# Normalising batch element by batch element between the layers of an eight-core attention stack

## The chip, the cores and the metric

The kernel runs on the eight cores of one Trainium2 chip. Each core takes two of the sixteen batch elements and all of the weights; the cores don't talk to each other. The metric is the device time of the slowest core, in microseconds (us): 335.14 before the change, the median of three runs (334.13 to 335.73).

A core has five engines that run side by side and meet at semaphores: TensorE (matmuls), VectorE, ScalarE, GpSimd and SyncE, which issues the DMAs. The profile calls them PE, DVE, ACT, POOL and SP.

## What is computed

Four layers follow one another on x (16 x 128 x 256), all with the same context.

```python
x = _L0_xattn_ref(x, ctx_2048, ...)     # 16 heads of 8, no normalisation
x = _L1_xattn_ref(x, ctx_2048, ...)     # layer norm, 16 heads of 16, then layer norm and an MLP
x = _L2_xattn_ref(x, ctx_2048, ...)     # twice: layer norm, 16 heads of 128; then layer norm and an MLP
x = _L3_xattn_ref(x, ctx_2048, ...)     # 32 query heads on 8 key heads, then a layer norm

def _layer_norm(x, scale, offset):
    mu = jnp.mean(x, axis=-1, keepdims=True)
    var = jnp.var(x, axis=-1, keepdims=True)
    return (x - mu) * jax.lax.rsqrt(var + LN_EPS) * scale + offset

x = res + _cross_attention(h, xf_1, ...)
h = _layer_norm(x, ln2_scale, ln2_offset)
```

Five times, then, the result of one stage is added to x and x is normalised before the next stage can begin. These five places are what the change is about.

## The kernel before

X holds a core's two batch elements as rows: 128 tokens on the partitions, element b in columns X[:, b]. The stages stand one behind another as phases, each a block of five instruction streams, written out by hand: `layer0_phase`, `heads_phase` (the first attention), `mlp_phase` "m1", `wide_phase` (two layers of 16 heads of 128), `mlp_phase` "m2" and `grouped_heads_phase`. A phase ends at a barrier of all engines. Ahead of its end each phase already does the start of the next one, which comes to it as an object of callbacks, `following`: `following.dve(dve, "statistics")` lets VectorE take the statistics of the next norm, and so on.

`TokenNorm` does a norm in eight steps, engine by engine. VectorE adds the stage's sum to X, then takes statistics of each element (`dve_gather`, L875) and their mean and variance (`dve_aggregate`, L886). GpSimd adds epsilon (L892) and raises to -0.5 (L895) for both elements in one instruction each, `pool_rstd`; "root" is these two. VectorE normalises the two elements (`dve_normalise_row`, L903), TensorE turns them so that features stand on the partitions (`pe_turn_tile`, L909; tile k has half the features of both elements), ScalarE and VectorE apply scale and offset ("affine", L913, L917, L2212, L2217) to one tile each, and ScalarE and VectorE split the result into a rounded part and the rest ("round", L921, L924). The matmuls take three products of rounded parts and rests (`mm3`, L44).

While such a chain runs, TensorE multiplies the identity by itself: `keep_busy(pe, bank, ident, n)` (L52), n products whose result nobody reads.

Layer 0 is different in that it goes by a table of steps. It also makes keys and values for the wide layers, in units 0 to 23 (`KeyValues`): ScalarE rounds a unit's weights (`act_hi`, L209), GpSimd takes the rest (`pool_lo`, L220) and, at each odd unit, the difference of two rows, kv_vb (L226); TensorE sums the unit (`pe_sum`), and VectorE or ScalarE sets it (L260, L250). `following_uses` says at which step TensorE computes the next phase's key stacks k0 to k3, turns t0 and t1, and query stacks q0 and q1. GpSimd's stream there is a loop over the units, with "root" ahead of unit `ROOT_BEFORE` = 22.

The wide phase sums its output projection of 16 heads, both elements side by side, in one bank, psO, adds it to X when the last head is in (L2431), and goes on with statistics of both elements. The MLP does the same with psO (L2078, L2040).

## Time and profile before

| | us |
|---|---|
| median of three runs | 335.14 |
| the profiled execution's own time | 335.39 |
| its span on the slowest core, core 2 | 333.2 |
| spans of the eight cores | 327.7 to 333.2 |
| TensorE busy, slowest core | 292.3 (88%) |
| VectorE busy | 175.0 (53%) |
| ScalarE busy | 182.1 (55%) |
| GpSimd busy | 171.0 (51%) |

The profile is one execution, taken by the hardware on every core. The span runs from the first to the last instruction of a core. TensorE's busy time counts its identity products too, so its share doesn't say how much of its work is wanted. The granted clock is the share of TensorE's full clock that it got: 1.0 is the upper of its two levels (2.4 GHz), 0.5 the lower. The view in order of time, from which most rows below are, gives for each group of instructions its start and its length in us, the engine, the line of the kernel, the operation and its tiles; in square brackets at the end stands how long the engine was idle ahead of it, and what it waited for.

### The profile page before, as it was taken

To read this page: it belongs to the slowest core of one execution; us is meant where nothing else is said; L and a number is where in the kernel's file an instruction comes from. 1 tells how busy PE (TensorE), PEld (TensorE's weight loads), DVE (VectorE), ACT (ScalarE), POOL (GpSimd) and SP (SyncE) were. 2 spreads that over 40 slices of the span, in tenths; PEclk is the share of its full clock that TensorE was granted. 3 is DMA by queue.
4 is the path that set the end of the run, shared out by engine and by line. 5 is a ranking of instruction groups with operands and counts; after the bars stand their busy time and mean duration, and the time that the engine had idled before them with its cause. 6 is when DMAs were issued, how large, how long until landed. Compare 5 with 4: busy or idle time off the path is not lost. (4 is left out here: it accounts for less than half of the span.)

```text
span 333.2 us, 7924 instructions; the slowest of 8 cores (327.7 to 333.2 us)
## 1 busy us (share of the span) xinstructions
PE 292.3 (88%) x2398; PEld 259.7 (78%) x2398; DVE 175.0 (53%) x360; ACT 182.1 (55%) x428; POOL 171.0 (51%) x176
## 2 busy tenths in 40 slices
PE   4889998898979999899889999889998889899792
PEld 3777876676868989788689998779997779887561
DVE  1669776643454642524355554555553441489915
ACT  3547557555534556445268887168768256326330
POOL 3143549854622997610258776258746526047601
PEclk9979999799979999999799999999999999999998
DMA  4764755555560323340560431023231240000000
GB/s 108 236 137 99 137 119 111 147 138 106 120 158 18 94 88 154 126 133 6 167 193 3 127 128 66 0 65 128 65 129 20 107 145 2 0 0 2 3 0 31
DMA packets 14535, 30.12 MB, mean 90 GB/s; under 512 B 2720, under 2 KB 9248, under 8 KB 13984
## 3 DMA queue, kind: packets, MB, share of 16 engines
q1 hardware_dynamic: 14496, 29.63, 32.3%
q8 instruction: 21, 0.34, 0.4%
q14 instruction: 18, 0.15, 0.2%
HBM read 29.36 MB, written 0.26 MB: 89 GB/s over the span
## 5 line engine op out<-in xcount | busy, mean ns | idle before, releaser
L2331 POOL TENSOR_TENSOR l_probs<-l_probs,l_rden 128x256 f32<-128x256 f32 x32 | 19.6, 613 | 25.3 <-DVE l_rden L2425 24.9
L2366 ACT ACTIVATE l_probs<-l_psS,l_peak 128x129 f32<-128x129 f32 x64 | 23.1, 368 | 17.2 <-DVE l_peak L2405 17.2
L553 ACT ACTIVATE l_probs<-l_psT 128x1024 f32<-128x1024 f32 x16 | 16.4, 1024 | 17.0 <-PE l_psT L796 17.0
L2200 POOL TENSOR_TENSOR l_w_odd<-stage,l_w_odd 128x512 fp32r<-128x512 f32 x16 | 20.5, 1278 | 5.9 <-ACT l_w_odd L2196 5.8
L2405 DVE TENSOR_REDUCE l_peak<-l_psS 128x2 f32<-128x258 f32 x32 | 13.6, 426 | 18.6 <-PE l_psS L2490 18.4
L2414 DVE TENSOR_SCALAR l_q_t<-l_psW,l_bq 128x256 f32<-128x256 f32 x32 | 15.5, 484 | 12.7 <-PE l_psW L44 10.1
L220 POOL TENSOR_TENSOR kv_w_odd<-stage,kv_w_odd 128x512 fp32r<-128x512 f32 x11 | 14.1, 1284 | 14.6 <-ACT kv_w_odd L209 14.6
L2504 PE MATMUL l_psA<-l_probsT,kv_v 128*128 128x128 f32 x128 | 19.9, 278 | 1.6 <-ACT l_probsT L2375 1.4
L44 PE MATMUL l_psW<-hT,w_shared 128*128 128x256 f32 x132 | 20.7, 295 | 0.4 <-DVE hT L1594 0.3
L1653 POOL TENSOR_TENSOR l_s_sb<-l_s_sb,l_peak 128x1024 f32<-128x1024 f32 (+1 forms) x8 | 14.3, 1791 | 11.1 <-DVE l_peak L1744 11.1
L2490 PE MATMUL l_psS<-kv_k,l_q_t 128*128 128x129 f32 x128 | 19.9, 277 | 0.1
L649 DVE TENSOR_REDUCE l_peak<-l_psS 128x4 f32<-128x1024 f32 x16 | 19.4, 1214 | 0.8 <-PE l_psS L780 0.8
L2420 DVE SCALAR_TENSOR_TENSOR l_attT<-l_psA,l_cols,l_attT 128x256 fp32r<-128x256 f32 x32 | 15.3, 478 | 7.9 <-ACT l_attT L2359 7.9
L2504 PEld LDWEIGHTS l_psA<-l_probsT,kv_v 128*128 128x128 f32 x128 | 17.0, 191 | 2.6 <-issue 2.6
L2490 PEld LDWEIGHTS l_psS<-kv_k,l_q_t 128*128 128x128 f32 x128 | 17.3, 193 | 0.8 <-issue 0.4
L44 PEld LDWEIGHTS l_psW<-hT,w_shared 128*128 128x128 f32 x132 | 16.9, 189 | 1.2 <-issue 0.7
L220 POOL TENSOR_TENSOR hT<-stage,hT 128x512 fp32r<-128x512 f32 x8 | 10.3, 1287 | 12.7 <-ACT hT L209 12.7
L2078 PE MATMUL m_psO<-stage,m_y 128*128 128x256 f32 x64 | 15.9, 379 | 0.0
L2359 ACT ACTIVATE l_attT<-l_psA,l_cols 128x256 fp32r<-128x256 f32 x32 | 15.1, 471 | 1.4 <-PE l_psA L2504 1.4
L44 PE MATMUL l_psW<-hT,l_w_odd 128*128 128x256 f32 x96 | 15.3, 295 | 0.4 <-POOL l_w_odd L2200 0.4
L2200 POOL TENSOR_TENSOR w_shared<-stage,w_shared 128x512 fp32r<-128x512 f32 x12 | 15.4, 1282 | 0.4 <-ACT w_shared L2196 0.4
L44 PE MATMUL l_psO<-w_shared,l_attT 128*128 128x256 f32 x96 | 15.3, 295 | 0.0
(291 smaller groups left out, 820.8 us busy)
## 6 DMA issues: line engine op xcount, KB each, us to landing
stage<-in_l_kv SPq DMA_DIRECT2D x16, 512.0 KB, 4.5
stage<-in_l_qo SPq DMA_DIRECT2D x16, 512.0 KB, 4.2
kv_rows<-in_l_vrows SPq DMA_DIRECT2D x32, 128.0 KB, 4.8
stage<-in_m_w SPq DMA_DIRECT2D x4, 1024.0 KB, 5.0
stage<-in_l_w SPq DMA_DIRECT2D x2, 512.0 KB, 5.8
stage<-in_l_w SPq DMA_DIRECT2D x2, 256.0 KB, 4.8
l_rows<-in_l_rows SPq DMA_DIRECT2D x1, 384.0 KB, 4.1
kv_v<-in_l_w SPq DMA_DIRECT2D x1, 320.0 KB, 3.4
```

The source lines that it names most:

```text
L44: ins = pe.matmul(out, lhs(a), rhs(b), start=first and n == 0, stop=last and n == len(terms) - 1)
L220: pool.tensor_tensor(self.w(n, 1), self.raw(n), self.w(n, 0).bitcast(F32), ALU.subtract).then_inc(self.s_lo, 1)
L553: act.activation(probs[:, m:m + 2], psT[:, :, :].rearrange("p h (k q) -> p h k q", k=LB), ACT.Exp, scale=SCALE).then_inc(expd, 1)
L649: dve.tensor_reduce(peak[:, n % 2, 2 * half:2 * half + 2].rearrange("p h q -> p (h q)"), psS[:, :, :].rearrange("p h (q k) -> p (h q) k", ...
L2078: ins = pe.matmul(psO[:, b * D:(b + 1) * D], y[:, n, b * P:(b + 1) * P], w_raw[:, c:c + D], start=n == 0 and b == 0, stop=n == FT - 1 and ...
L2200: return eng.tensor_tensor(half_of(weight(j % 2, 1, part, 0, PART), half), raw_part(j, part, half), half_of(weight(j % 2, 0, part, 0, PART ...
L2331: pool.tensor_tensor(p, p, rden[:, h % 2].rearrange("p (b a) -> p b a", a=1) .to_broadcast([P, GROUP, P]), ALU.mult).then_inc(normed, 1)
L2366: ins = act.activation(probs[:, h % 2, b], psS[h % 2][:, b, 0:KEYS], ACT.Exp, bias=peak[:, h % 2, b:b + 1], accum_out=den[:, h % 2, b:b + 1])
L2414: dve.tensor_scalar(q_t[:, h % (LEAD + 1)], psum("q", h)[:, 0:TOK], SCALE, bq[:, layer, m:m + 1], ALU.mult, ALU.add)\
L2420: dve.scalar_tensor_tensor(attT[:, 1, c % QH], psA[c % 2][:, 0:TOK], col(c, C_EV), attT[:, 0, c % QH].bitcast(F32), ALU.add, ALU.subtract) ...
L2490: ins = pe.matmul(psS[h % 2][:, b, 0:KEYS], q_t[:, h % (LEAD + 1), b * P:(b + 1) * P], kv.k[:, h, b], start=True, stop=True)
L2504: ins = pe.matmul(psA[c % 2][:, b * P:(b + 1) * P], kv.v[:, c // H, b, c % H * P:(c % H + 1) * P], probsT[:, c % 2, b * P:(b + 1) * P], st ...
```

## The change

The norm goes element by element. `dve_sum_row` adds one element, takes its statistics and its mean and variance, and only then the other element follows; `pool_rstd_rows` takes one root for each element; `pe_turn_rows` turns both halves of element 0, multiplies identities, and then turns both halves of element 1. The MLP m1 and the wide phase let element 0's sum be complete first: the last matmuls are those of element 1, and the elements get banks of their own. In the wide phase the sums of the last three heads (`LATE`) go to the score banks, psE, and the sums of the heads before them are added to X ahead of them, in one instruction. There are fewer identity products ahead of the turns (5 to 2, 9 to 4), and some between them.

Layer 0's exit keeps one root for both elements. There GpSimd's stream changes: the root goes between the rest of unit 21's weights and its kv_vb; GpSimd then waits for both normalised rows, and ahead of its last kv_vb for the rounding. The query stacks q0 and q1 go one step earlier, each ahead of the unit of its step.

```diff
-    def pool_lo(self, pool, n):
+    def pool_lo(self, pool, n, between=None):
 
         pool.wait_ge(self.s_hi, n + 1)
         pool.tensor_tensor(self.w(n, 1), self.raw(n), self.w(n, 0).bitcast(F32), ALU.subtract).then_inc(self.s_lo, 1)
+        if between:
+            between()
         if n % 2:
...
-    following_uses = {OUT - 9: "k0", OUT - 5: "k1", OUT + 3: "k2", OUT + 7: "k3", OUT + 4: "t0", OUT + 5: "t1", OUT + 9: "q0",
-                      OUT + 10: "q1"}
+    following_uses = {OUT - 9: "k0", OUT - 5: "k1", OUT + 3: "k2", OUT + 7: "k3", OUT + 4: "t0", OUT + 5: "t1", OUT + 8: "q0",
+                      OUT + 9: "q1"}
...
+            following.pool(pool, "power")
+
+            def root():
+                following.pool(pool, "root")
+                following.pool(pool, "normalised")
+
+            def rounded():
+                following.pool(pool, "rounded")
+
             for n in range(kv.EARLY):
-                if n == ROOT_BEFORE:
-                    following.pool(pool, "root")
-                kv.pool_lo(pool, n)
+                kv.pool_lo(pool, n, {ROOT_BEFORE - 1: root, kv.EARLY - 1: rounded}.get(n))
...
+    def dve_aggregate_row(self, dve, g, b):
+        dve.wait_ge(self.s_gathered, g * GROUP + b + 1)
+        dve.sem_inc(self.s_gate, 1)
+        dve.bn_aggr(self.mean_var[:, b], self.stats[:, b]).then_inc(self.s_aggregated, 1)
...
+    def dve_sum_row(self, dve, g, b, out, ps, x, added):
+
+        dve.tensor_tensor(out, ps, x, ALU.add).then_inc(added, 1)
+        dve.wait_ge(added, b + 1)
+        dve.bn_stats(self.stats[:, b], out).then_inc(self.s_gathered, 1)
+        self.dve_aggregate_row(dve, g, b)
...
+    def pool_rstd_rows(self, pool, g):
+        for b in range(GROUP):
+            pool.wait_ge(self.s_aggregated, g * GROUP + b + 1)
...
+            pool.tensor_scalar(self.shifted[:, b:b + 1], self.mean_var[:, b, 1:2], self.eps, 1.0, ALU.add, ALU.mult)\
+                .then_inc(self.s_shift, 1)
+            pool.wait_ge(self.s_shift, g * GROUP + b + 1)
+            pool.tensor_tensor(self.rstd[:, b:b + 1], self.shifted[:, b:b + 1], self.power[:, b:b + 1], ALU.pow)\
+                .then_inc(self.s_rooted, 1)
...
+    def pe_turn_rows(self, pe, g, ps, ident, busy, n):
+
+
+        for b in range(GROUP):
+            if b:
+                keep_busy(pe, busy, ident, n)
+            pe.wait_ge(self.s_normed, g * GROUP + b + 1)
+            for k in range(KT):
+                ins = pe.transpose(ps[k][:, b * P:(b + 1) * P], self.xn[:, b, k * P:(k + 1) * P], ident[:, :])
+                if b == GROUP - 1:
+                    ins.then_inc(self.s_turned, 1)
...
+            elif what == "power":
+                ln.pool_setup(pool)
+            elif what == "normalised":
+                pool.wait_ge(ln.s_normed, GROUP)
+            elif what == "rounded":
+                pool.wait_ge(ln.s_lo, KT)
...
-            keep_busy(pe, psX[0], ident, 5)
-            for k in range(KT):
-                following.pe(pe, f"t{k}", psN[k])
+            keep_busy(pe, psX[0], ident, 2)
+            following.pe(pe, "tiles", psN, psX[0], 2)
...
+    LAST_ROWS = 2 if name == "m1" else 0
...
+                both = [(n, b) for b in range(GROUP)]
+                late = [(m, 1) for m in range(FT - LAST_ROWS, FT)]
+                for m, b in both if n < FT - LAST_ROWS else [(n, 0)] + (late if n == FT - 1 else []):
...
-                keep_busy(pe, psH[0], ident, 9)
+                keep_busy(pe, psH[0], ident, 4)
...
+                following.pe(pe, "tiles", psW, psH[0], 3)
...
+    LATE = 3
+    PARTLY = END - LATE + 1
...
+                layer = tail(s, PARTLY)
+                if layer is not None:
+                    dve.wait_ge(x_biased, layer + 1)
+                    dve.wait_ge(headed, (layer + 1) * H - LATE)
...
+                    for n, b in {H - 2: [(m, 0)], H - 1: [(m, 0), (m - 1, 1), (m, 1)]}.get(m, [(m, 0), (m, 1)]):
...
-                    keep_busy(pe, psO, ident, 9)
...
+                    keep_busy(pe, psO, ident, 4)
+                    if r < LAYERS:
+                        ln.pe_turn_rows(pe, r, [bank("l", r * KT + k) for k in range(KT)], ident, psO, 3)
+                    else:
+                        following.pe(pe, "tiles", [bank("next", k) for k in range(KT)], psO, 3)
```

The order of the instructions, at three places.

GpSimd at the end of layer 0, before (hT, kv_w_odd and l_xcs are slots for the units' weights):

```order
L220 TENSOR_TENSOR hT<-stage,hT 128x512
L220 TENSOR_TENSOR kv_w_odd<-stage,kv_w_odd 128x512
L226 TENSOR_TENSOR kv_vb<-kv_rows 128x256
L872 MEMSET l_ln_power 128x2
L892 TENSOR_SCALAR l_ln_shifted<-l_ln_mean_var 128x2
L895 TENSOR_TENSOR l_ln_rstd<-l_ln_shifted,l_ln_power 128x2
L220 TENSOR_TENSOR l_xcs<-stage,l_xcs 128x512 x2
L226 TENSOR_TENSOR kv_vb<-kv_rows 128x256
L389 UNCONDITIONAL_BRANCH
```

and with the change:

```order
L220 TENSOR_TENSOR hT<-stage,hT 128x512
L220 TENSOR_TENSOR kv_w_odd<-stage,kv_w_odd 128x512
L906 TENSOR_SCALAR l_ln_shifted<-l_ln_mean_var 128x2
L909 TENSOR_TENSOR l_ln_rstd<-l_ln_shifted,l_ln_power 128x2
L228 TENSOR_TENSOR kv_vb<-kv_rows 128x256
L220 TENSOR_TENSOR l_xcs<-stage,l_xcs 128x512 x2
L228 TENSOR_TENSOR kv_vb<-kv_rows 128x256
L391 UNCONDITIONAL_BRANCH
```

The root (its shift and its power) moved ahead of unit 21's kv_vb, and the memset left this place. The two new waits stand behind the root and ahead of the last kv_vb.

VectorE at the end of the first wide layer, before (l_attT is a head's rounding, X the addition of psO):

```order
L2425 RECIPROCAL l_rden<-l_den 128x2
L2420 SCALAR_TENSOR_TENSOR l_attT<-l_psA,l_cols,l_attT 128x256 x3
L2431 TENSOR_TENSOR X<-l_psO,X 128x512
L875 BN_STATS l_ln_stats<-X 128x6 x2
L886 BN_AGGR l_ln_mean_var<-l_ln_stats 128x2 x2
L903 TENSOR_SCALAR xn<-X,l_ln_mean_var,l_ln_rstd 128x256 x2
L2217 TENSOR_SCALAR full<-l_psW,l_cols 128x256
```

and with the change:

```order
L2469 SCALAR_TENSOR_TENSOR l_attT<-l_psA,l_cols,l_attT 128x256 x2
L2480 TENSOR_TENSOR X<-l_psO,X 128x512
L2469 SCALAR_TENSOR_TENSOR l_attT<-l_psA,l_cols,l_attT 128x256
L897 TENSOR_TENSOR X<-l_psS,X 128x256
L899 BN_STATS l_ln_stats<-X 128x6
L889 BN_AGGR l_ln_mean_var<-l_ln_stats 128x2
L897 TENSOR_TENSOR X<-l_psS,X 128x256
L899 BN_STATS l_ln_stats<-X 128x6
L889 BN_AGGR l_ln_mean_var<-l_ln_stats 128x2
L928 TENSOR_SCALAR xn<-X,l_ln_mean_var,l_ln_rstd 128x256 x2
```

One addition of 512 columns moved ahead of the last head's rounding; behind it each element has its own addition, statistics and aggregate.

TensorE at the end of the first attention, before (kv_w is a unit of keys and values, l_psS and l_psT lend their banks to the turns of xn):

```order
L1409 MATMUL l_psS<-w_shared,l_attT 128x256 x2
L44 MATMUL l_psW<-cT,kv_w_odd 128x256 x12
L44 MATMUL l_psO<-l_kv_w,cT 128x256 x12
L52 MATMUL l_psS<-ident 128x128 x5
L909 MATMUL l_psT<-ident,xn 128x128 x2
L909 MATMUL l_psS<-ident,xn 128x128 x2
L52 MATMUL l_psS<-ident 128x128 x3
```

and with the change:

```order
L44 MATMUL l_psO<-l_kv_w,cT 128x256 x12
L52 MATMUL l_psS<-ident 128x128 x2
L945 MATMUL l_psT<-ident,xn 128x128
L945 MATMUL l_psS<-ident,xn 128x128
L52 MATMUL l_psS<-ident 128x128 x2
L945 MATMUL l_psT<-ident,xn 128x128
L945 MATMUL l_psS<-ident,xn 128x128
L52 MATMUL l_psS<-ident 128x128 x3
```

Five identity products became two, and two more now stand between element 0's turns and element 1's.

## Rows read from the trace of the kernel before

**Rows 1.** Spans and mean granted TensorE clocks of all cores.

```profile
core 0: 328.4 us, clock 0.993
...
core 2: 333.2 us, clock 0.975
```

**Rows 2.** Stretch view, core 2: length, engines' busy time, then granted clock, DMA.

```profile
96.00:98.00 2.00, 2.00 (x11) 2.00 (x11) 0.81 (x3) 0.09 (x1) 0.00 (x0) 0.50 0.66 188
```

**Rows 3.** Exit A in order of time, core 2: start us, us, engine, line, operation.

```profile
88.04 0.46 DVE L886 BATCH_NORM_AGGREGATE l_ln_mean_var<-l_ln_stats 128x2 f32<-128x6 f32 x2
...
88.47 0.73 POOL L226 TENSOR_TENSOR kv_vb<-kv_rows 128x256 f32<-128x256 f32 x1
...
89.41 0.20 POOL L892 TENSOR_SCALAR l_ln_shifted<-l_ln_mean_var 128x2 f32<-128x2 f32 x1 [0.17 <-POOL l_ln_power L872]
...
89.75 0.71 POOL L895 TENSOR_TENSOR l_ln_rstd<-l_ln_shifted,l_ln_power 128x2 f32<-128x2 f32 x1
...
90.13 1.59 PE L44 MATMUL l_psS<-cT,hT 128*128 128x256 f32 x12
...
90.43 2.57 POOL L220 TENSOR_TENSOR l_xcs<-stage,l_xcs 128x512 fp32r<-128x512 f32 x2
90.57 2.58 DVE L903 TENSOR_SCALAR xn<-X,l_ln_mean_var,l_ln_rstd 128x256 f32<-128x256 f32 x2 [2.07 <-POOL l_ln_rstd L895]
...
93.67 0.47 DVE L1105 SCALAR_TENSOR_TENSOR l_k_t<-l_psW,l_cols,l_k_t 128x256 fp32r<-128x256 f32 x1
...
94.39 0.42 PE L909 MATMUL l_psW<-ident,xn 128*128 128x128 f32 x2 [0.80 <-DVE l_k_t L1105]
...
94.86 2.81 PE L44 MATMUL l_psS<-kv_w_odd,cT 128*128 128x256 f32 x12
...
103.69 0.68 DVE L260 TENSOR_TENSOR kv_v<-l_psS,kv_vb 128x512 f32<-128x512 f32 x1
```

**Rows 4.** Exit A in order of time, core 0.

```profile
88.36 1.60 PE L44 MATMUL l_psS<-cT,hT 128*128 128x256 f32 x12
...
93.16 1.67 PE L44 MATMUL l_psS<-kv_w_odd,cT 128*128 128x256 f32 x12
...
100.49 0.68 DVE L260 TENSOR_TENSOR kv_v<-l_psS,kv_vb 128x512 f32<-128x512 f32 x1
```

**Rows 5.** Exit D in order of time, core 2.

```profile
206.68 2.56 PE L44 MATMUL l_psO<-l_w_odd,l_attT 128*128 128x256 f32 x18
...
207.65 0.48 DVE L2420 SCALAR_TENSOR_TENSOR l_attT<-l_psA,l_cols,l_attT 128x256 fp32r<-128x256 f32 x1 [0.71 <-ACT l_attT L2359]
...
212.72 0.74 DVE L903 TENSOR_SCALAR xn<-X,l_ln_mean_var,l_ln_rstd 128x256 f32<-128x256 f32 x2 [1.45 <-POOL l_ln_rstd L895]
...
214.45 0.54 DVE L2217 TENSOR_SCALAR full<-l_psW,l_cols 128x256 f32<-128x256 f32 x1 [1.00 <-PE l_psW L909]
```

**Rows 6.** Exit C in order of time, core 2.

```profile
154.08 2.75 PE L2078 MATMUL m_psO<-stage,m_y 128*128 128x256 f32 x12
...
156.94 0.69 DVE L2040 TENSOR_TENSOR X<-m_psO,m_xb 128x512 f32<-128x512 f32 x1 [2.39 <-PE m_psO L2078]
...
160.33 0.74 DVE L903 TENSOR_SCALAR xn<-X,l_ln_mean_var,l_ln_rstd 128x256 f32<-128x256 f32 x2 [1.47 <-POOL l_ln_rstd L895]
...
161.88 0.54 DVE L2217 TENSOR_SCALAR full<-m_psW,l_cols 128x256 f32<-128x256 f32 x1 [0.81 <-PE m_psW L909]
```

**Rows 7.** Exit B in order of time, core 2.

```profile
139.73 1.28 PE L52 MATMUL l_psS<-ident 128*128 128x128 f32 x10
...
140.68 0.73 DVE L903 TENSOR_SCALAR xn<-X,m_ln_mean_var,m_ln_rstd 128x256 f32<-128x256 f32 x2
```

**Rows 8.** End of the last layer in order of time, core 2.

```profile
326.56 0.42 DVE L1762 TENSOR_TENSOR l_xb<-l_psS,l_xb 128x256 f32<-128x256 f32 x1 [0.81 <-PE l_psS L1880]
...
329.38 0.29 POOL L1680 TENSOR_SCALAR l_y_shifted<-l_y_mean_var 128x1 f32<-128x1 f32 x1 [0.34 <-DVE l_y_mean_var L1767]
329.82 0.62 POOL L1682 TENSOR_TENSOR l_y_root<-l_y_shifted,l_y_power 128x1 f32<-128x1 f32 x1
```

More of the change, by code:

```diff
@@ L1291, in _ @@
                 dve.wait_ge(outp, b + 1)
-                dve.tensor_tensor(x(b), psX[b][:, 0:D], xb[:, b], ALU.add).then_inc(added, 1)
-            dve.wait_ge(added, GROUP)
-            following.dve(dve, "statistics")
+                following.dve(dve, "sum", (b, x(b), psX[b][:, 0:D], xb[:, b], added))
             for n in kv_at[END]:
@@ L1933, in dve_opens @@
         def dve_opens(dve, what, ps=None):
-            if what == "statistics":
-                ln.dve_statistics(dve, 0, x)
+            if what == "sum":
+                b, out, bank, before, added = ps
+                ln.dve_sum_row(dve, 0, b, out, bank, before, added)
             elif what == "normalise":
@@ L1968, in mlp_phase @@
         psW = [t.bank(f"psW{i}") for i in range(2)] if wide_next else None
-        psO = t.bank("psO")
+        psO = [t.bank(f"psO{b}") for b in range(GROUP)] if wide_next else [t.bank("psO")]
+        psO = psO if wide_next else [psO[0][:, b * D:(b + 1) * D] for b in range(GROUP)]
         psN = None if wide_next else [t.bank(f"psN{i}") for i in range(KT + 1)]
@@ L1981, in _ @@
                 stage.load(sp, ahead, 0)
-                sp.wait_ge(outp, 1)
+                sp.wait_ge(outp, GROUP)
                 stage.load(sp, ahead, 1)
@@ L2038, in _ @@
             dve.wait_ge(x_biased, GROUP)
-            dve.wait_ge(outp, 1)
-            dve.tensor_tensor(X[:, :, :], psO[:, :].rearrange("p (b d) -> p b d", b=GROUP), xb[:, :, :],
-                              ALU.add).then_inc(added, 1)
+            for b in range(GROUP):
+                dve.wait_ge(outp, b + 1 if wide_next else GROUP)
+                bank = psO[b][:, 0:D]
+                if wide_next:
+                    following.dve(dve, "sum", (b, x(b), bank, xb[:, b], added))
+                else:
+                    dve.tensor_tensor(x(b), bank, xb[:, b], ALU.add).then_inc(added, 1)
             if wide_next:
-                dve.wait_ge(added, 1)
-                following.dve(dve, "statistics")
                 dve.wait_ge(ln.s_turned, KT)
@@ L2095, in _ @@
                 following.pe(pe, "values", None, psN[KT])
-            pe.wait_ge(added, 1)
+            pe.wait_ge(added, GROUP)
             if wide_next:
-                keep_busy(pe, psH[0], ident, 9)
+                keep_busy(pe, psH[0], ident, 4)
                 for k in range(KT):
                     pe.wait_ge(ln.s_affine[k], 1)
-                for k in range(KT):
-                    following.pe(pe, f"t{k}", psW[k])
+                following.pe(pe, "tiles", psW, psH[0], 3)
                 keep_busy(pe, psH[0], ident, 3)
@@ L2233, in dve_opens @@
         def dve_opens(dve, what, n=None):
-            if what == "statistics":
-                ln.dve_statistics(dve, 0, x)
+            if what == "sum":
+                b, out, bank, before, added = n
+                ln.dve_sum_row(dve, 0, b, out, bank, before, added)
             elif what == "normalise":
@@ L2436, in _ @@
                     r = layer + 1
-                    dve.wait_ge(added, r)
                     if r < LAYERS:
-                        ln.dve_statistics(dve, r, x)
                         ln.dve_normalise(dve, r, x)
                     else:
-                        following.dve(dve, "statistics")
                         dve.wait_ge(ln.s_turned, LAYERS * KT)
@@ L2536, in _ @@
                     keep_busy(pe, psT, ident, 4)
-                    pe.wait_ge(added, r)
-                    keep_busy(pe, psO, ident, 9)
-                    for k in range(KT):
-                        if r < LAYERS:
-                            ln.pe_turn_tile(pe, r, k, bank("l", r * KT + k), ident)
-                        else:
-                            following.pe(pe, f"t{k}", bank("next", k))
+                    if r < LAYERS:
+                        pe.wait_ge(added, r * GROUP)
+                    else:
+                        pe.wait_ge(summed_last, GROUP)
+                    keep_busy(pe, psO, ident, 4)
+                    if r < LAYERS:
+                        ln.pe_turn_rows(pe, r, [bank("l", r * KT + k) for k in range(KT)], ident, psO, 3)
+                    else:
+                        following.pe(pe, "tiles", [bank("next", k) for k in range(KT)], psO, 3)
                     keep_busy(pe, psO, ident, 2)
```

76 lines of the change are left out of this document (40 added, 36 removed).

## The prediction

> **What bounds the kernel.** I read first the spans and clocks of the cores [rows 1]: the time is that of the slowest core, core 2, and core 0, which runs the same program, is 4.8 us shorter at a higher mean clock. So two things cost time: the chain that all cores share, and stretches in which TensorE's granted clock is at its lower level (0.5, 1.2 GHz). One of those on core 2 is shown in the stretch view [rows 2]. I then read the order of time at the five places where a layer's result is normalised for the next. They are the only places the change touches, and each is a serial chain: the engines take turns, and TensorE waits or multiplies identities. Call them exit A (layer 0 into the first attention), B (attention into the first MLP), C (that MLP into the wide layers), D (wide layer 0 into 1) and E (wide layer 1 into the second MLP). Durations are those of core 2's profiled execution, whose own time is 335.39 us (span 333.2); that is 0.25 above the median, 335.14.
>
> **Exit A, GpSimd held back.** VectorE's two row normalisations take 2.58 us here and 0.74 at D [rows 3, 5]. The difference is GpSimd: its two splits of stage into l_xcs (2.57 us for two) run from 90.43, and the rows end with them. Also the root stands behind a kv_vb subtraction of 0.73 and a memset, although the aggregates are ready at 88.50 (88.04 + 0.46). Now the root goes ahead of kv_vb, GpSimd waits until both rows are normalised, and only then does kv_vb and the two splits.
>
> Step by step: the shift, which now starts at 89.41 and 0.34 ahead of the root, can start some 0.3 after 88.50; the root then runs 89.15 to 89.85; the rows, at 0.74 for two, 89.96 to 90.7. Before they ended at 93.15, so 2.45 earlier. Behind them on VectorE stand a kv_v addition (0.68) and the rounding of the third key stack (0.47), which now end at 91.9; TensorE's second pair of turns comes 0.25 after that (before: 94.14 to 94.39), at about 92.1, and key-value unit 21 at about 92.5, where it began at 94.86 [rows 3]. TensorE is in unit 20 until 91.72 and turns the first pair at once, so the idle stretch of almost 3 us that it had there goes. On core 2 unit 21 took 2.81 us for 12 matmuls, the lower clock; core 0, with the higher clock, took 1.67 [rows 4]. From the start of unit 21 to the last kv_v addition core 0 needs 100.49 - 93.16 = 7.33 us. The work after the change is the same five blocks in another order, with the first query stack ahead of unit 22. That stack needs the rounded rows: TensorE is ready for it at about 94.8, the rounding ends at about 95, so 0.2 is added. So the last addition comes at 92.5 + 7.53 = 100.0 against 103.69 on core 2: **-3.65**. On core 0 unit 20 ends at 89.96, 1.76 ahead of core 2, so the addition comes at 98.3 against 100.49: -2.2. I take -3.65, as the slowest core is one that lost its clock here; the bounds are -2.2 (it still does) and -3.75.
>
> What is queued behind the new waits on GpSimd: the first holds kv_vb and the splits of units 22 and 23, which end at about 94.2 instead of 93.0. TensorE now wants unit 22 after 95, so that is covered by about 3 us; without cover it would cost 1.2. SP's last loads of keys and values wait for these same instructions and go out up to 2.5 us later; what they bring is used in the next phase. The second wait holds one kv_vb until the rounding is done, which is wanted only by the last kv_v addition. The memset moves to where GpSimd waits for weights: nothing.
>
> **Exit C, row by row.** The down projection now ends with four matmuls that belong to batch element 1 alone: 12 take 2.75 [rows 6], so element 0's sum is complete 0.92 earlier and its addition starts at 156.02 instead of 156.94. What the chain addition, statistics, aggregate, then the next element, costs in this very form stands in the last layer [rows 8]: from the first addition to the end of the second element's root 330.44 - 326.56 = 3.88 us. So the second root ends at 159.90, the second row is normalised by 160.42, where it ended at 161.07: -0.65. Turning both halves of element 1 last, with element 0 already done, brings VectorE's affine one turn of 0.12 closer to the row: 0.69 behind instead of 0.81 (161.07 to 161.88). Together **-0.75**.
>
> **Exits D and E.** Eighteen matmuls end the projection, 0.142 each from 206.68 [rows 5]. The change runs nine, then needs the last head's rounding, which ends at 208.13; 0.2 later three finish element 0, at 208.76, and six element 1. Nothing is lost by ending at 209.6: element 1's sum is wanted only after element 0's addition, statistics and aggregate. The partial addition of 0.69 fits the 0.71 that VectorE waits for ScalarE ahead of that rounding [rows 5]. Addition at 208.86 (0.1 behind, as in C), second root at 212.74, second row ending at 213.26 instead of 213.46; then the affine 0.69 later, 213.95 instead of 214.45: **-0.5** in each, E repeating D.
>
> **Exit B.** The rows there start at 140.68 [rows 7] behind a kv_v addition on VectorE that waits for TensorE's last unit. The roots, which end some 0.45 later in this form, stay under it, so the rows don't move. But two identity products now stand between element 0's turns and element 1's: ten matmuls, five products, took 1.28 [rows 7], so two take 0.5, and element 1 is ready after 0.2. With the other half following, **+0.35**.
>
> At the exit of the second MLP one addition of 512 columns, 0.69 as in C, becomes two of 0.42 [rows 6, 8]; TensorE is then in the value projection, which hides it, and uncovered it costs 0.15. The identity products that are dropped (nine to four plus three) cost and give nothing on the path, as TensorE waits there.
>
> **Sum:** -3.65 - 0.75 - 0.5 - 0.5 + 0.35 = -5.05, so 335.39 becomes 330.3, and against the median **330.1 us**, 1.5% less.
>
> **A rule that speaks against the row form.** In the last layer the second element's shift takes 0.29 us while VectorE works on the other row [rows 8]; that is within the 3.88. The Trainium skill, "SBUF — State Buffer", section "Who interferes with whom", says that VectorE in its two-port modes and GpSimd take one port pair as an exclusive lock and whichever issues second fully blocks. By that rule, which the 2.58 us of exit A bear out, row 0's normalisation would also hold up GpSimd's shift for row 1. By it the sum loses at most one normalisation, half of 0.74, in C, D and E each: 331.2.
>
> **Rivals.**
> - *The low clock stays on the slowest core at A*, or moves there: A gives -2.2, so 331.6. For it: it appears on core 2 and not on core 0 with the same program. Against: the idle that precedes it goes. 0.17.
> - *Both stretches go*: core 2 has another after C, eight matmuls and the next blocks, worth about what A's is, 3.65 - 2.2 = 1.5: 328.6. 0.15.
> - *The holding does nothing*: the rows of A are slow for another reason. Then only the row form is left, -1.4: 333.7. Against: rows ending with GpSimd's instructions, on core 0 too. 0.07.
> - *The row form gives nothing* in C to E, as in B, because identity products or VectorE's own order hold element 1: -3.65 + 0.35, so 331.8. 0.06.
> - *Slower: the shortened runs of identity products let the clock fall* at B, D and E, on the slowest core, where they are now all at the upper level, and A keeps its stretch. Each costs about 1.5. The other terms are then -3.6, so from three new stretches on the kernel is slower, 336.0, and with a fourth in C's place beside the old, 337.5. Against: TensorE's waits between the products are under a microsecond. 0.05. The Trainium skill, "TensorE: Matmul & The Clock Gate", part 1, says that the lower level is the default and activity releases it; by it dropping products speaks for this rival, and the trace agrees in so far as the stretch at A follows a TensorE that idled.
>
> **Numbers.** About 0.5% can be told from no change. The forecast has 0.50. Below 333.5 (faster) lie it, the first two rivals and the fourth: 0.88. Within 0.5%: the third and part of the last, 0.09. Slower: 0.03. The range reaches from both clocks gone, with 0.3 for the spread of the runs, to the second bound of A with the row form at nothing (335.14 - 2.2 + 0.35 = 333.3): 328.3 to 333.3.
>
> **What would show it.** In the profile after: the two normalisations of A near 0.41 each, root before kv_vb, unit 21 at the upper clock and about 2.4 us after the end of unit 20's turns at most; the first addition in C 0.9 and in D 0.5 ahead of the end of the projection; the affine of D some 4.9 to 5.1 us after that addition; at B the turns of element 1 half a microsecond behind those of element 0. Normalisations over 1 us at A, or a second root that ends over 4.3 us behind the first addition, or a new stretch at clock 0.5 after B, D or E, would make it wrong.

## The result, and the profile after

The changed kernel takes 330.21 us, median of four runs (329.41 to 331.51), against 335.44 (334.13 to 336.47) for the kernel before on the same chip: ratio 0.985, 95% interval 0.981 to 0.988. In a later group of runs it took 330.73 (six runs) at a ratio of 0.981 (0.977 to 0.985). Forecast were 330.1 us and a faster kernel. In some groups of runs below, single executions, of the kernel before too, ran several per cent long on part of the cores, so there only the profiled execution is used, and kernels are compared by stretches.

The profiled execution takes 329.77 us. Its slowest core is another one than before [rows 1]:

```profile
core 1: 328.2 us, clock 0.985
core 2: 326.2 us, clock 0.991
```

**How the stretches are worked out.** A core's span also holds layer 0, which the change leaves as it was ahead of exit A but for a memset, and A starts anywhere from 84.4 to 91.1 us in the profiles of this study. So I cut every core's order of time at the same instructions: A runs from the start of layer 0's last pair of aggregates to the start of the last kv_v addition; A' on to B's first addition; B on to VectorE's affine; C from ScalarE's last gelu to VectorE's affine; D and E from the last head's reciprocal to VectorE's affine; the others lie between. "To the end" is from A's start to the end of the last instruction that the view in order of time lists for the core. Medians over the eight cores, in us:

| kernel | A | A' | B | B to C | C | C to D | D | D to E | E | rest | to the end |
|---|---|---|---|---|---|---|---|---|---|---|---|
| before | 14.73 | 33.07 | 5.47 | 12.14 | 7.53 | 40.44 | 10.58 | 41.50 | 10.65 | 64.92 | 241.74 |
| before, second profile | 14.16 | 33.06 | 5.47 | 12.14 | 7.53 | 40.43 | 10.58 | 41.50 | 10.66 | 64.92 | 240.92 |
| after | 11.59 | 33.23 | 5.67 | 12.22 | 6.72 | 40.45 | 10.10 | 41.80 | 10.46 | 64.99 | 237.26 |
| after, second profile | 11.61 | 33.22 | 5.67 | 12.21 | 6.72 | 40.47 | 10.09 | 41.77 | 10.46 | 64.97 | 237.30 |
| exit A alone | 11.58 | 33.23 | 5.47 | 12.14 | 7.53 | 40.42 | 10.58 | 41.50 | 10.65 | 64.92 | 238.05 |
| row form alone | 14.15 | 33.06 | 5.67 | 12.50 | 6.72 | 40.42 | 10.09 | 41.76 | 10.46 | 64.98 | 239.91 |
| after, no hold | 12.52 | 33.23 | 5.67 | 12.21 | 6.72 | 40.45 | 10.09 | 41.77 | 10.46 | 64.98 | 238.14 |
| after, late root | 11.67 | 33.24 | 5.67 | 12.21 | 6.72 | 40.44 | 10.10 | 41.77 | 10.46 | 64.97 | 237.29 |
| after, late queries | 11.76 | 33.06 | 5.67 | 12.22 | 6.72 | 40.43 | 10.09 | 41.77 | 10.45 | 64.98 | 237.22 |
| after, turns by tile | 11.61 | 33.22 | 5.67 | 12.06 | 6.86 | 40.47 | 10.24 | 41.62 | 10.60 | 64.89 | 237.24 |
| one product at A's end | 11.61 | 32.78 | 5.34 | 12.11 | 6.72 | 40.45 | 10.09 | 41.77 | 10.45 | 64.96 | 236.30 |
| four products at A's end | 11.61 | 32.79 | 5.33 | 12.21 | 6.72 | 40.44 | 10.09 | 41.78 | 10.46 | 64.97 | 236.45 |

Where TensorE has the same clock, a stretch mostly repeats within 0.1 us from core to core and chip to chip; single cores take 0.3 to 1.1 us longer in B to C, C to D, D to E or the rest, which the medians leave out. The kernels other than before and after are those of the experiments below. 14.13 at A is the kernel before with the upper clock, 15.20 to 15.65 with a stretch at the lower. The exits are then read in the order of time, as in [rows 3 to 7]. Exit A with the change, core 2:

```profile
86.74 0.46 DVE L889 BATCH_NORM_AGGREGATE l_ln_mean_var<-l_ln_stats 128x2 f32<-128x6 f32 x2
87.51 0.19 POOL L906 TENSOR_SCALAR l_ln_shifted<-l_ln_mean_var 128x2 f32<-128x2 f32 x1 [0.31 <-DVE l_ln_mean_var L889]
87.85 0.71 POOL L909 TENSOR_TENSOR l_ln_rstd<-l_ln_shifted,l_ln_power 128x2 f32<-128x2 f32 x1
88.67 0.74 DVE L928 TENSOR_SCALAR xn<-X,l_ln_mean_var,l_ln_rstd 128x256 f32<-128x256 f32 x2 [1.47 <-POOL l_ln_rstd L909]
88.86 1.61 PE L44 MATMUL l_psS<-cT,hT 128*128 128x256 f32 x12
89.68 0.75 POOL L228 TENSOR_TENSOR kv_vb<-kv_rows 128x256 f32<-128x256 f32 x1 [1.11 <-DVE xn L928]
90.31 0.77 PE L934 MATMUL l_psW<-ident,xn 128*128 128x128 f32 x4
91.12 1.66 PE L44 MATMUL l_psS<-kv_w_odd,cT 128*128 128x256 f32 x12
...
97.97 1.50 PE L52 MATMUL l_psT<-ident 128*128 128x128 f32 x12
98.31 0.69 DVE L262 TENSOR_TENSOR kv_v<-l_psS,kv_vb 128x512 f32<-128x512 f32 x1 [0.23 <-PE l_psS L44]
99.72 0.33 SPq L1209 DMA_DIRECT2D l_rows<-in_l_rows  x1
...
100.02 1.11 PE L1357 MATMUL l_psS<-l_k_t,l_q_early 32*128 32x128 f32 x16 [0.55 <-PEq L391]
```

The two normalisations take 0.74 where they took 2.58 [rows 3], the root stands ahead of kv_vb, and TensorE goes from unit 20 (ending 90.47) into the turns and unit 21 without a gap of note. Unit 21 starts 4.38 behind the aggregate's start; it was 6.82. The line at 97.97 is what limits the exit now: identity products end at 99.47, half a microsecond behind the last kv_v addition (99.00), and SP, first of the next phase, starts 0.25 behind them. The stretch view of the same core has the upper clock where [rows 2] had 0.50:

```profile
94.00:96.00 2.00, 2.00 (x20) 2.00 (x19) 1.12 (x3) 0.75 (x2) 0.55 (x1) 1.00 0.98 156
96.00:98.00 2.00, 2.00 (x20) 2.00 (x19) 0.40 (x1) 1.40 (x3) 0.00 (x0) 1.00 0.68 222
```

Exit C and exit D with the change, core 2, in order of time; a row's xn stands ahead of the turns of that row:

```profile
149.19 2.75 PE L2124 MATMUL m_psO<-stage,m_y 128*128 128x256 f32 x12
151.19 0.42 DVE L897 TENSOR_TENSOR X<-m_psO,m_xb 128x256 f32<-128x256 f32 x1 [1.52 <-PE m_psO L2124]
...
156.18 0.54 DVE L2264 TENSOR_SCALAR full<-m_psW,l_cols 128x256 f32<-128x256 f32 x1 [0.67 <-PE m_psW L945]
...
199.47 1.31 PE L44 MATMUL l_psS<-l_w_odd,l_attT 128*128 128x256 f32 x9
...
201.07 1.30 PE L44 MATMUL l_psS<-l_w_odd,l_attT 128*128 128x256 f32 x9 [0.29 <-DVE l_attT L2469]
201.78 0.42 DVE L897 TENSOR_TENSOR X<-l_psS,X 128x256 f32<-128x256 f32 x1 [0.85 <-PE l_psS L44]
...
204.18 0.18 DVE L889 BATCH_NORM_AGGREGATE l_ln_mean_var<-l_ln_stats 128x2 f32<-128x6 f32 x1 [0.20 <-DVE l_ln_stats L899]
204.41 0.41 DVE L928 TENSOR_SCALAR xn<-X,l_ln_mean_var,l_ln_rstd 128x256 f32<-128x256 f32 x1
204.66 0.21 POOL L916 TENSOR_SCALAR l_ln_shifted<-l_ln_mean_var 128x1 f32<-128x1 f32 x1 [0.36 <-DVE l_ln_mean_var L889]
...
205.68 0.41 DVE L928 TENSOR_SCALAR xn<-X,l_ln_mean_var,l_ln_rstd 128x256 f32<-128x256 f32 x1 [0.86 <-POOL l_ln_rstd L919]
206.63 0.56 ACT L2259 ACTIVATE full<-l_psW,l_cols 128x256 f32<-128x256 f32 x1 [6.29 <-PE l_psW L945]
206.76 0.54 DVE L2264 TENSOR_SCALAR full<-l_psW,l_cols 128x256 f32<-128x256 f32 x1 [0.67 <-PE l_psW L945]
207.56 1.97 PE L973 MATMUL l_psW<-full,stage 128*128 128x256 f32 x8 [0.46 <-ACT full L2259]
```

Both first additions come ahead of the projection's end, 0.75 in C (151.94) and 0.6 in D (202.37), where 0.9 and 0.5 were forecast (the forecast's own times, 156.02 and 208.86, give 0.81 and 0.74). The second root ends 3.81 and 3.79 behind them, under the 4.3, and VectorE's affine in D is 4.98 behind the addition, within the 4.9 to 5.1. But TensorE's next product, the last line, waits for ScalarE's tile, not for VectorE's. The kernel before had, at the same place:

```profile
214.00 0.56 ACT L2212 ACTIVATE full<-l_psW,l_cols 128x256 f32<-128x256 f32 x1 [6.45 <-PE l_psW L909]
...
214.92 1.97 PE L936 MATMUL l_psW<-full,stage 128*128 128x256 f32 x8
```

From the projection's eighteen matmuls, 206.68 [rows 5] and 199.47, VectorE's affine moved from 7.77 to 7.29, which is the forecast -0.5; ScalarE's from 7.32 to 7.16 and TensorE's next product from 8.24 to 8.09, which is -0.15.

Exit B with the change, core 2: two identity products stand between the elements, and element 1's first turn starts 0.56 behind element 0's last:

```profile
136.19 0.27 PE L945 MATMUL l_psS<-ident,xn 128*128 128x128 f32 x1
136.30 0.61 PE L52 MATMUL l_psS<-ident 128*128 128x128 f32 x4
136.75 0.27 PE L945 MATMUL l_psT<-ident,xn 128*128 128x128 f32 x1
```

### The profile page after: what moved, and what is told of

The parts are those of the page before. It is cut to its first block and busy times, and to the rows that moved or that the text cites. A ratio compares the mean times of both kernels' runs of the same rounds, so it can differ in the third digit from the quotient of the medians.

```text
span 328.2 us, 7932 instructions; the slowest of 8 cores (324.4 to 328.2 us)
## 1 busy us (share of the span) xinstructions
PE 284.5 (87%) x2384; PEld 253.0 (77%) x2384; DVE 178.7 (54%) x366; ACT 181.7 (55%) x428; POOL 173.2 (53%) x184
```

## Experiments

### Exit A alone, and the row form alone

The kernel before with GpSimd's order and waits and the queries' step. Its central lines (the others are those of the change):

```diff
...
-                if n == ROOT_BEFORE:
-                    following.pool(pool, "root")
-                kv.pool_lo(pool, n)
+                kv.pool_lo(pool, n, {ROOT_BEFORE - 1: root, kv.EARLY - 1: rounded}.get(n))
...
```

> The kernel before with exit A's edits alone (GpSimd's order and its two waits, the queries' step). Measured from layer 0's last aggregate to its last kv_v addition, the kernel before takes 14.1 us on cores with the upper clock and 15.2 to 15.7 on those that lost it; the changed kernel 11.6 on all. My theory: this exit alone makes 3.65 of the gain of 5, so about 331.5 us (330.8 to 332.3), 11.6 us there on every core and no stretch at the lower clock there; exits C, D, E as before (7.53, 10.58 and 10.65 us by the same milestones). Rival, the clock at A has to do with the identity products or with chance, not with the exit: low stretches at A stay on some cores, 13 us there, time 333. The stretch at the lower clock after exit C, which three cores had before and one has after, tells whether it hangs on the row form: by that rival it stays on about three cores here, otherwise it goes as in the changed kernel.

Measured: 332.72 us in the profiled execution, above what I expected; A took 11.56 to 11.62 on every core with the upper clock throughout, C, D and E as before. The rival falls. "To the end" falls from a mean over the cores of 241.79 to 238.12: -3.67. That this is near the 3.65 is chance: A and A' make -3.07 of it, and -0.59 is the lower clock behind C, which three cores had in the profile of before and none has here. My expectation counted one such core in the changed kernel; that was a misreading, as its core 5, with 41.48 in C to D, had the upper clock there.

The changed kernel with those edits undone:

```diff
...
-                kv.pool_lo(pool, n, {ROOT_BEFORE - 1: root, kv.EARLY - 1: rounded}.get(n))
+                if n == ROOT_BEFORE:
+                    following.pool(pool, "root")
+                kv.pool_lo(pool, n)
...
```

> The changed kernel with exit A as in the kernel before: the row form alone. My theory: -0.75 at C, -0.5 at D and E, +0.35 at B, so about 333.8 us (333 to 334.8), with stretches at the lower clock at A on some cores again and 14.1 to 15.7 us there. By the trace of the changed kernel less than that: 0.82 at C, but D and E give only 0.15 to 0.2 each where TensorE's next product starts, so 334.4. Rival, the row form also keeps the clock up: below 333.

Measured: 331.49 us in the profiled execution, below both numbers and where the rival put it. Part of that is layer 0, whose slowest core reached A at 88.11 where the profile of before had 89.43. But one core alone lost its clock at A (15.55), where that profile had four and its second had three, and none behind C: that the row form helps to keep the clock up is not ruled out. By stretches the row form gives 0.48 against the kernel before with the upper clock (239.91 against 240.39 on its core 0), and on top of exit A 0.79 (238.05 to 237.26); between B and C it lost 0.3 in this kernel alone, which I did not follow up.

### The parts of exit A

Without GpSimd's wait for the normalised rows (from here on: the hold):

```diff
                 following.pool(pool, "root")
-                following.pool(pool, "normalised")
```

> The changed kernel without GpSimd's wait for the normalised rows at exit A; the early root, the wait for the rounding and the queries' order stay. My theory, the wait is what counts: the two normalisations, 0.73 us in the changed kernel, take 1.8 to 2.6 again beside GpSimd's splits, unit 21 starts 1.0 to 1.8 us later after the aggregate, the stretch at A is 12.6 to 13.4 us (more where the clock falls), and the time 331.3 to 333. Rival, the early root alone does it: 11.6 us and 330.2, as the changed kernel.

Core 1, in order of time:

```profile
87.94 0.74 POOL L228 TENSOR_TENSOR kv_vb<-kv_rows 128x256 f32<-128x256 f32 x1
88.08 2.05 DVE L927 TENSOR_SCALAR xn<-X,l_ln_mean_var,l_ln_rstd 128x256 f32<-128x256 f32 x2 [1.48 <-POOL l_ln_rstd L908]
...
88.63 2.62 POOL L220 TENSOR_TENSOR l_xcs<-stage,l_xcs 128x512 fp32r<-128x512 f32 x2
...
91.37 0.43 PE L933 MATMUL l_psW<-ident,xn 128*128 128x128 f32 x2 [0.80 <-DVE l_k_t L1141]
91.83 1.67 PE L44 MATMUL l_psS<-kv_w_odd,cT 128*128 128x256 f32 x12
```

The profiled execution takes 331.19 us. The rows take 2.05 again beside GpSimd's work, and A 12.52 on all cores: +0.93, at the lower end of what I expected. The Trainium skill, "SBUF — State Buffer", section "Who interferes with whom", calls the port pair of the two engines an exclusive lock; by that rule, the trace agrees here: the two rows take 0.74 alone, and 2.05 beside kv_vb and the first split, where the first row ends 0.16 behind kv_vb (88.83, 88.67) and the second 0.15 behind the split (90.12, 89.97). With the hold, but the root behind kv_vb:

```diff
-        if between:
+        if between and n == self.EARLY - 1:
             between()
...
+                if n == ROOT_BEFORE - 1:
+                    root()
```

> The changed kernel with the root behind unit 21's kv_vb again, as in the kernel before; GpSimd still waits for the normalised rows behind it. Without the hold the stretch at A (last aggregate of layer 0 to the last kv_v addition) was 12.52 us on every core, with both edits 11.6, before 14.13. My theory: kv_vb's 0.74 us lies ahead of the root again and the rows end as much later; TensorE is in unit 20 until about 1.1 us behind the rows, so a part is covered, and the stretch is 11.8 to 12.35 us. Rival, the hold alone does all and the early root is covered by unit 20: 11.6. Other rival, the early root is the larger part: over 13.

Measured 331.46 us, and 11.67 at A, near the first rival: with the hold in place the early root is worth 0.08. Unit 21 does start 0.47 later in this kernel (4.85 behind the aggregate's start), but the rounding that q0 waits for ends no later (6.65 against 6.81), as ScalarE first sets unit 20's kv_k in both. So either of the two edits would have brought more than half: against A and A' of the kernel before at the upper clock (47.2) the hold alone gives 2.3 (44.9), the early root alone 1.45 (45.75), both 2.4 (44.82). And the queries back by one step:

```diff
-    following_uses = {OUT - 9: "k0", OUT - 5: "k1", OUT + 3: "k2", OUT + 7: "k3", OUT + 4: "t0", OUT + 5: "t1", OUT + 8: "q0",
-                      OUT + 9: "q1"}
+    following_uses = {OUT - 9: "k0", OUT - 5: "k1", OUT + 3: "k2", OUT + 7: "k3", OUT + 4: "t0", OUT + 5: "t1", OUT + 9: "q0",
+                      OUT + 10: "q1"}
```

> The changed kernel with the query stacks q0 and q1 back one step, each behind the unit of its step. My theory: the blocks between unit 21 and the phase's end are the same and TensorE runs them without a gap, so the place of the queries is worth at most 0.3 us: 329.9 to 330.5, and the wait of 0.2 to 0.3 for the rounding ahead of q0 goes. Rival, the queries' order is needed for part of A's gain, as the last query's rounding would then end the phase: 0.5 us or more slower, 330.7 and up.

Measured 330.04 us (four runs, 328.99 to 330.55), A and A' together 44.82: the same. What A loses, A' gives back: the products at the phase's end start behind the last query and end where they did.

### Turns by tile

```diff
-        for b in range(GROUP):
-            if b:
-                keep_busy(pe, busy, ident, n)
-            pe.wait_ge(self.s_normed, g * GROUP + b + 1)
-            for k in range(KT):
+        for k in range(KT):
+            for b in range(GROUP):
+                if b and k == 0:
+                    keep_busy(pe, busy, ident, n)
+                pe.wait_ge(self.s_normed, g * GROUP + b + 1)
                 ins = pe.transpose(ps[k][:, b * P:(b + 1) * P], self.xn[:, b, k * P:(k + 1) * P], ident[:, :])
-                if b == GROUP - 1:
-                    ins.then_inc(self.s_turned, 1)
+            ins.then_inc(self.s_turned, 1)
```

> The changed kernel with TensorE's turns at exits B to E again tile by tile (first half of both elements, then the second half); sums, statistics and roots stay row by row. My prediction counted the row order as bringing VectorE's affine 0.3 us closer to the second row at D and E and 0.12 at C. The trace of the changed kernel says that TensorE starts from ScalarE's tile at D, so there the order is worth nothing. Theory now: VectorE's affine at D comes 0.14 to 0.28 later, ScalarE's and the next layer's first matmul not at all; at C and B, where a barrier follows, 0.1 to 0.3 later; in all 0.2 to 0.6 us slower. At E VectorE's affine comes 0.47 behind the last turn in the changed kernel and 0.11 at the other exits; if it waits for something else than TensorE it doesn't move here, else it comes 0.14 to 0.28 later. Rival, the prediction's: 0.3 later at D's next matmul too, 0.9 us slower in all.

Measured: 331.56 us in the one execution; VectorE's affine 0.14 later at C, D and E; to TensorE's next product behind D it takes from the end of the second row 1.47 us in this kernel, 1.47 in the changed kernel and 1.46 before. What C, D and E lose comes back in the stretches beside them, and "to the end" is 237.24 against 237.26. In all, the row order of the turns is worth nothing, less than I expected here too.

### What holds exit A's end, and the clock

One identity product instead of six at the end of layer 0, none between the rows at B:

```diff
-            keep_busy(pe, psT[:, 0], ident, 6)
+            keep_busy(pe, psT[:, 0], ident, 1)
...
-            following.pe(pe, "tiles", psN, psX[0], 2)
+            following.pe(pe, "tiles", psN, psX[0], 0)
```

> The changed kernel with two cuts of identity products: one instead of six at the end of layer 0, where in the changed kernel they end 0.45 us behind the last kv_v addition and the next phase starts 0.25 behind them, and none instead of two between the elements' turns at B. Theory: the phase starts 0.4 to 0.5 us earlier (AB, from the last kv_v addition to B's first addition, 32.8 instead of 33.24) and B takes 5.45 instead of 5.67, so 0.6 us faster, 329.6. Rival, fewer products let the clock fall at the start of the next phase: low stretches there, and slower than the changed kernel by 1 us or more.

Measured: 330.81 us (four runs, 329.10 to 333.62). Seven cores took 32.76 to 32.80 in A' and 5.24 to 5.34 in B; the median to the end is 0.96 less. The eighth took 35.48 in A'. TensorE there:

```profile
99.17 0.38 PE L52 MATMUL l_psT<-ident 128*128 128x128 f32 x2
100.78 1.11 PE L1357 MATMUL l_psS<-l_k_t,l_q_early 32*128 32x128 f32 x16 [1.23 <-PEq L391]
```

and in the stretch view:

```profile
104.00:106.00 2.00, 2.00 (x18) 1.80 (x17) 1.28 (x2) 1.64 (x4) 1.78 (x2) 0.50 0.00 0
```

Both came true: the products did hold the barrier, and without them TensorE idled 1.23 us instead of 0.55 on the cores, and one of the eight fell to 1.2 GHz behind it. The Trainium skill, "TensorE: Matmul & The Clock Gate", part 1, says the lower level is the default and activity releases it; by that rule, the trace agrees on this core, while the other seven kept the upper level. Two more kernels followed, the changed one unchanged, and the cut one with four products (`ident, 4`):

> The changed kernel, unchanged, for a second profile and beside the next one on the same chip. Theory: 11.6 us at A on every core and no stretch at the lower clock there; from layer 0's last aggregate to the end 236.9 to 238.3 us as in its first profile; 329.5 to 331 us. The lower clock after C, on one core of eight in its first profile, tells whether that stretch is still there: none again speaks for chance, two or three for a cause that the change leaves.

> As the kernel with the two cuts, but with four identity products at the end of layer 0 instead of one, so that they end with the last kv_v addition. With one, TensorE idled for 1.23 us ahead of the next phase, and one core of eight then ran it at the lower clock, 2.7 us longer; the other seven took 32.78 us there (33.24 in the changed kernel). Theory: VectorE's addition holds the barrier and not the products, so 32.8 us on every core with an idle of 0.6 to 0.7 us and no low stretch, B 5.33, in all 0.8 us less from layer 0's last aggregate to the end than the changed kernel (236.5 against 237.3), and a time 0.5 to 1 us below it where the runs agree as well as that. Rival: any cut there lets the clock fall on some cores, with 35 us there and no gain.

Measured: 330.73 (329.93 to 331.73) and 329.98 us (327.37 to 332.78), six runs each, which the intervals (ratios 0.977 to 0.985 and 0.972 to 0.985) don't tell apart. By stretches the second is 0.85 shorter (237.30 to 236.45), A' 32.75 to 32.85 on all eight cores and none at the lower clock there. TensorE's wait ahead of the phase is 0.56 again, where I expected 0.6 to 0.7. And the kernel before once more:

> The kernel before, unchanged, for a second profile of its eight cores. If the low stretches at A belong to its exit, some cores show them again with 15.2 to 15.7 us there, and the others 14.1; if those after C belong to it, some cores take 42.0 instead of 40.4 us from C's affine to the end of wide layer 0's heads. If they are chance of one execution, fewer show up: none after C in four profiles of kernels with the old or the new exits would say so.

Measured: 335.28 us; three cores at A with 15.30 to 15.65, one behind C with 41.99. Counted over all kernels of this study, the lower clock came up at A on 8 of 24 profiled cores with the old exit A and on none of 88 with the new, the one of the cut above apart, which fell in the next phase. Behind C it came up on 4 of the 16 cores of the kernel before, and on none of 80 in the ten profiles with the row form, the one with 40 instructions more (below) apart; nor on the eight with exit A alone.

### VectorE's affine at E

At E VectorE's affine comes 0.46 behind the last turn, elsewhere 0.11. Of the changed kernel:

```profile
258.66 0.41 PE L945 MATMUL l_psW<-ident,xn 128*128 128x128 f32 x2 [0.19 <-DVE xn L928]
...
259.06 0.56 ACT L950 ACTIVATE full<-l_psW,m_cols 128x256 f32<-128x256 f32 x1 [5.00 <-PE l_psW L945]
259.53 0.54 DVE L954 TENSOR_SCALAR full<-l_psW,m_cols 128x256 f32<-128x256 f32 x1 [1.02 <-PE l_psW L945]
```

The kernel with four products, with 40 and then 3 more VectorE instructions that compute nothing, at the wide phase's start:

```diff
             dve.wait_ge(bq_set, 1)
+            for _ in range(40):
+                dve.sem_inc(ln.s_gate, 1)
```

> The kernel with four identity products at the end of layer 0 and none between the rows at B, with 40 more semaphore instructions on VectorE at the start of the wide phase, which compute nothing. At exit E of the changed kernel VectorE's affine starts 0.46 us behind TensorE's last turn on all eight cores, and 0.11 at B, C and D and at E of the kernel before. If that 0.35 comes from where the instruction stands in VectorE's stream (its supply), it goes or moves to another place when the stream ahead of it is 40 instructions longer: E 10.1 instead of 10.46. Rival, it comes from something E does in this form (a wait, a bank): 0.46 again and E 10.46. The 40 instructions themselves cost up to 2 us behind exit C.

```profile
258.81 0.41 PE L945 MATMUL l_psW<-ident,xn 128*128 128x128 f32 x2 [0.19 <-DVE xn L928]
...
259.21 0.56 ACT L950 ACTIVATE full<-l_psW,m_cols 128x256 f32<-128x256 f32 x1 [5.01 <-PE l_psW L945]
259.33 0.54 DVE L954 TENSOR_SCALAR full<-l_psW,m_cols 128x256 f32<-128x256 f32 x1 [0.67 <-PE l_psW L945]
```

The one execution takes 332.52 us. E is 10.10 on every core, and the 0.35 stands in D to E instead (42.12). Against the kernel without the 40, core 2, VectorE's first l_q_t there starts 2.43 instead of 2.08 us behind D's affine, and TensorE's next score matmul 3.17 instead of 2.82; a rounding of the last head is 0.35 later once more, which slack behind it hides. The 40 instructions lengthen C to D by 3.1 us (43.55), TensorE waits 2.93 there on every core, and four of the eight fell to the lower clock behind it. With three (rows of core 2):

> The same kernel with 3 such instructions instead of 40. With 40 the hold of 0.35 us at E was gone on all cores (E 10.10) and the stretch from D to E was 0.35 longer (42.12 instead of 41.77): it had moved to an earlier instruction of VectorE's stream. With 3 it should fall on the second row's normalisation or just ahead of it, where VectorE waits 0.86 us for the root anyway: E 10.1 to 10.25, D to E 41.77, and C to D at most 0.25 longer than 40.46. From layer 0's last aggregate to the end 236.1 to 236.5 us, against 236.45 of the kernel with four products and 237.3 of the changed kernel; in time no difference from the former that can be told (328 to 331 us). Rival, 3 instructions don't move it: E 10.46.

```profile
253.83 0.55 POOL L919 TENSOR_TENSOR m_ln_rstd<-m_ln_shifted,m_ln_power 128x1 f32<-128x1 f32 x1
254.84 0.41 DVE L928 TENSOR_SCALAR xn<-X,m_ln_mean_var,m_ln_rstd 128x256 f32<-128x256 f32 x1 [1.21 <-POOL m_ln_rstd L919]
255.92 0.54 DVE L954 TENSOR_SCALAR full<-l_psW,m_cols 128x256 f32<-128x256 f32 x1 [0.67 <-PE l_psW L945]
```

The 0.35 went one VectorE row up: the second normalisation starts 0.46 behind the root's end, where it was 0.11, and the affine is prompt. I expected its wait for the root to hide it; it comes on top of the wait. E stays 10.45, and the median to the end 236.45, as with four products; its nine runs (median 333.62, 329.17 to 336.57) spread too widely to compare times. So the 0.35 hangs on where an instruction stands in VectorE's stream.

## Why the prediction came out as it did

The total was right to 0.1 us, and that is luck in part. One step failed: exits D and E, with the stretch between them, brought +0.07 on the slowest cores where -1.0 was forecast. A second change of clock, -1.51 in C to D, stood among the rivals and not in the sum, and layer 0 ahead of A, where the change does no more than move a memset, was 0.70 longer on the core that is slowest now. These cancelled. For the two slowest cores, core 2 before and core 1 after, the stretches give: A and A' -3.87, B +0.20, B to C +0.18, C -0.82, C to D -1.51, D -0.49, D to E +0.77, E -0.21, rest +0.06, and layer 0 ahead of them +0.70; together -4.99.

- **Exit A** (-3.65): right in its mechanism, and -3.87 in size. The blocks behind unit 21 ran closer together than I took them (7.19 for 7.53), and 0.18 came back as the identity products hold the phase's end. On cores with the upper clock it is -2.4, where I said -2.2. Both the early root and the hold move the rows up, as my working has it (the rows end 2.44 earlier behind the aggregates, forecast 2.45); but behind the hold the early root adds 0.08 to the exit, so the hold would have done nearly all. The queries count for nothing.
- **The low clock at A** went, as taken: 0 of 8 cores twice. What I called an idle stretch of almost 3 us were three waits between the turns, 0.30, 0.97 and the 0.80 of [rows 3], and they are gone.
- **Exit C** (-0.75): -0.81.
- **Exits D and E** (-0.5 each): the step that failed. It measured the gain at VectorE's affine, "the affine 0.69 later, 213.95 instead of 214.45". The affine did move so at D (-0.48), but the next product starts from ScalarE's tile, and for that only the row's earlier end counts, 0.15. I had the ScalarE row in the order of time and ended the sum at the wrong engine; 0.30 of the gain at D comes back in D to E, in the medians. At E a barrier follows VectorE's affine, so there the end of my sum was the right one, and with the affine prompt E took 10.10, -0.55 (the kernel with 40 more instructions). But in the changed kernel the affine starts 0.35 late, and E gives -0.19 there and -0.18 at the next phase's first product. By the medians D, D to E and E make -0.37.
- **Exit B** (+0.35): +0.20. The two products do stand between the rows, and dropping them gives 0.3; the mechanism is right, the size was too large.
- **Rivals.** The row form as a whole gives 0.79 on top of exit A, between my 1.4 and the rival that gave it nothing. The lock that the prediction held against the row form costs it 0.02 at D: GpSimd's second shift, which runs while VectorE normalises row 0, starts 0.30 behind its aggregate (204.36 to 204.66), as the first does (203.11 to 203.41), and takes 0.21 instead of 0.19. The rule as the prediction applies it is not borne out there, and the measurement decides. That the holding does nothing is out: alone it gives 2.3. No new stretch at the lower clock came up behind B, D or E. The rival that both stretches go came half true: none behind C in either profile of the change, against three and one of eight before. That exit A or the row form does it is not shown: with exit A alone, which keeps the old C, and with the row form alone none came up on eight cores each. What gave -1.5 on core 2 didn't reach the total in full, since another core with a longer layer 0 was then the slowest.

Still open: the 0.3 between B and C in the kernel with the row form alone, and, at the upper clock, steps of about 0.5 in D to E on one or two cores of either kernel (the 0.77 above has one) and of 1.05 in C to D on one core of the changed kernel. The wait for the rounding, the memset's place and the shorter runs of identity products ahead of the turns were not undone by themselves.

## What to carry to other kernels

A gain counts where the engine that sets the path next picks it up: follow the order of time to the first instruction that waits, and end the sum there, not at the last instruction of the chain. Two edits against one wait are not added up, as the second finds the wait gone. And a time of the slowest of eight cores moves with chance stretches of the clock; stretches between the same instructions, core by core, tell 0.1 us where the time can't tell 1.

## What the hardware showed that I had not expected

- VectorE's affine at E starts 0.35 us late on all eight cores, and which instruction is late moves with the number of instructions ahead, semaphore instructions among them. What happens at that place, no row shows. A longer stream ahead shifts it, and doesn't remove it: with 40 more, two others are late between D and E, and the path pays for the first.
- Forty semaphore instructions in a row on VectorE lengthened the path by 3.1 us, 78 ns each.
- After TensorE idled, only some cores lost the clock, with one program: one of eight behind 1.23 us, four of eight behind 2.93, in one profile each.
- In layer 0 a stretch at the lower clock around 58 to 72 us came up on one to four cores of every kernel profiled here, the changed ones too. In both profiles of the change the slowest core, core 1, had the longest of them, from about 62.5 to 69 and from 64 to 71 us. Ahead of A, rather than at the exits, lies most of the spread that is left between cores: in the first profile of the change A starts at 85.5 to 89.6, while the times to the end lie within 1.4. The clock is not all of it, as core 7, the last to reach A, has no such stretch.
